# Two mixture-of-experts layers: every expert for every token, or only the two picked experts, with rows sorted through DRAM

## The chip, the cores and the metric

One NeuronCore of a Trainium2 chip (trn2). The metric is device microseconds (us) of the whole kernel. Engines: PE (TensorE, with its weight loads as PEld), DVE (VectorE), ACT (ScalarE), POOL (GpSimd), SP (SyncE, which issues most DMAs). Each engine runs its own queue in order; they meet at semaphores.

## The reference

`x` is (2, 1024, 128) in float32. Four layers in a row, each added to its own input:

```python
x = x + attn_a(layernorm(x))   # causal, ALiBi, 16 heads of 8
x = x + ffn(layernorm(x))
x = x + attn_b(layernorm(x))   # 8 heads of 16 in shifted windows of 64, result doubled
x = x + ffn(layernorm(x))      # the same weights again

def ffn(x):                    # D, H, N, K = 128, 256, 8, 2
    scores = x @ Wr.T + br
    w = softmax(scores)
    idx = top_k(scores + biases_N, K)
    val = take(w, idx); val = val / sum(val)
    h = einsum('md,ndh->nmh', x, Wl1) + bl1           # every expert, 512 columns
    a, b = h[..., :H], h[..., H:]
    y = einsum('nmh,nhd->nmd', silu(a) * b, Wl2) + bl2
    return einsum('mn,nmd->md', ew, y)                # ew: val at the two picks, else 0
```

## The kernel before

The 2048 tokens lie in SBUF as 16 tiles of 128 (`xs`), four tiles are a quad, two quads a batch. The program is unrolled, and every engine has its own list of work. The order comes from written plans: `ORDER` for attention A (8 units of 4 heads and one batch, each with 10 steps of 2 half-steps, `STEPS`), and `B_PLAN` for attention B (16 pairs of windows, 21 steps). A causal mask is POOL's (`mask_of`, L706) and stands in the first three and last three steps of each unit; PE's `weigh_values` (L1533) waits for it, and the next scores stand behind it in PE's queue.

An expert stage (`moe`, L1726 on PE and its twins) takes four quads in turn. A quad has 16 items (`ITEMS`, L154): 8 experts by two halves of 128 hidden columns. In one item PE makes the two 128 x 512 tiles a and b in PSUM from weights as the stationary operand and 512 tokens as the moving one; float32 precision comes from three one-pass products of high and low parts each (L1647 to L1649, weights split once into `w1_hi` and `w1_lo`). ACT takes silu with the bias (L940), DVE adds the bias to b and multiplies (L1287), POOL multiplies with the token's weight for that expert, which is 0 for six of the eight (L735), and PE multiplies with `w2_s` in float32, which the profile shows as two records (L1659), adding all 16 items in one bank. The result is transposed and added to `xs` (L1309). The token weights are spread over partitions by way of DRAM (L635, L647). Norm (L450, L467, `rstd` by POOL at L479), transposes (L484), router (L1590) and the choice of the experts (`route_steps`, L1134 to L1214, 23 narrow DVE instructions for a quad) of the next quad are put between the items of one. The first quad is routed inside the last attention unit (`EARLY`). The last part of attention A for batch 1, transposes and projection (`finish_batch_1`, `ctx_finish`, `project_1`), and the first quad's q, k, v of attention B are also put between items.

SP issues in one queue: loads at the start, stores and loads of the split queries and keys (L592, L602), the row maxima of each half unit (L630, waits for `MAX`), `load_late` and `load_w2` in units 5 and 6, then the expert weights and the output (L652).

## Time and profile before

| | us |
|---|---|
| median of 3 runs (lowest to highest) | 683.16 (681.51 to 687.72) |
| the profiled execution | 684.42 |
| its span, first to last instruction | 682.7 |
| PE, DVE, ACT, POOL busy | 612.2, 454.0, 357.1, 263.0 |

The profiled execution's own time is 1.7 us over its span. Matmuls overlap, so the busy time of PE is not PE at its peak; register, semaphore and DMA-issuing instructions are not counted as busy. In the rows below a line is one group of instructions: line in the code, engine, operation, output <- inputs, shapes, count. What follows "<-" in brackets or after the last bar is what the engine waited for ahead of it.

### The profile page before, as it was taken

To read this page: it belongs to the slowest core of one execution; us is meant where nothing else is said; L and a number is where in the kernel's file an instruction comes from. 1 tells how busy PE (TensorE), PEld (TensorE's weight loads), DVE (VectorE), ACT (ScalarE), POOL (GpSimd) and SP (SyncE) were. 2 spreads that over 40 slices of the span, in tenths; PEclk is the share of its full clock that TensorE was granted. 3 is DMA by queue.
4 is the path that set the end of the run, shared out by engine and by line. 5 is a ranking of instruction groups with operands and counts; after the bars stand their busy time and mean duration, and the time that the engine had idled before them with its cause. 6 is when DMAs were issued, how large, how long until landed. Compare 5 with 4: busy or idle time off the path is not lost. (4 is left out here: it accounts for less than half of the span.)

```text
span 682.7 us, 10782 instructions
## 1 busy us (share of the span) xinstructions
PE 612.2 (90%) x3864; PEld 335.3 (49%) x3864; DVE 454.0 (66%) x847; ACT 357.1 (52%) x668; POOL 263.0 (39%) x303
## 2 busy tenths in 40 slices
PE   1788888888888889899999999988998999999997
PEld 1243333233332322476665666644656666666564
DVE  3887888888887873368475574666986665847432
ACT  1657776777668787624353433445644533435331
POOL 1334213122034441355755546601002546554553
PEclk9997999999999998999999999999999999999999
DMA  6445052063420000300303011000003030030400
GB/s 134 131 116 89 7 161 68 10 101 42 150 62 4 2 2 3 125 0 2 123 1 124 1 70 56 0 1 1 1 2 125 0 99 26 2 123 1 155 17 15
DMA packets 29062, 36.76 MB, mean 54 GB/s; under 512 B 4412, under 2 KB 23492, under 8 KB 28996
## 3 DMA queue, kind: packets, MB, share of 16 engines
q1 hardware_dynamic: 29008, 36.07, 19.5%
q8 instruction: 31, 0.51, 0.3%
q14 instruction: 23, 0.19, 0.1%
HBM read 28.39 MB, written 7.47 MB: 53 GB/s over the span
## 5 line engine op out<-in xcount | busy, mean ns | idle before, releaser
L735 POOL TENSOR_TENSOR hidden<-gated,wide_or_masked 128x512 f32<-128x512 f32 x128 | 166.6, 1306 | 169.6 <-DVE gated L1287 65.9
L1071 DVE TENSOR_REDUCE tile_max<-ps 128x2 f32<-128x1024 f32 (+1 forms) x144 | 171.3, 1222 | 29.7 <-PE ps L1493 23.3
L839 ACT ACTIVATE probs<-ps 128x512 f32<-128x512 f32 (+1 forms) x320 | 155.3, 561 | 58.0 <-PE ps L1514 57.8
L1287 DVE SCALAR_TENSOR_TENSOR gated<-ps,bl_s,silu 128x512 f32<-128x512 f32 x128 | 95.9, 749 | 123.0 <-ACT silu L940 92.0
L940 ACT ACTIVATE silu<-ps,bl_s 128x512 f32<-128x512 f32 x128 | 88.0, 689 | 163.8 <-PE ps L1649 161.2
L1647 PE MATMUL ps<-xn_t_hi,w_lo 128*128 128x512 f32 x256 | 140.3, 548 | 1.2 <-DVE ctx_tok L1095 0.7
L1659 PE MATMUL ps<-hidden,w_s 128*128 128x512 f32 x256 | 130.5, 594 | 0.0
L1514 PE MATMUL ps<-stacked_k_q 54*128 54x512 bf16 (+3 forms) x384 | 84.1, 339 | 20.7 <-ACT probs L839 18.6
L1649 PE MATMUL ps<-xn_t_hi,w_hi 128*128 128x512 f32 x256 | 100.8, 394 | 0.0
L1648 PE MATMUL ps<-xn_t_lo,w_hi 128*128 128x512 f32 x256 | 99.8, 390 | 0.0
L706 POOL TENSOR_SCALAR_AFFINE_SELECT probs<-probs 128x512 f32<-128x512 f32 x64 | 39.9, 636 | 122.3 <-ACT probs L839 122.2
L1533 PE MATMUL ps<-probs,v_ones 128*9 128x512 f32 (+3 forms) x768 | 79.9, 505 | 4.7 <-ACT ctx_s L847 4.7
L1479 PE MATMUL ps<-stacked_k_q 51*128 51x512 bf16 (+3 forms) x384 | 69.2, 333 | 9.0 <-DVE tile_max L1071 5.5
L1514 PEld LDWEIGHTS ps<-stacked_k_q 54*128 54x128 bf16 x384 | 23.3, 94 | 105.1 <-ACT probs L839 90.2
L1647 PEld LDWEIGHTS ps<-xn_t_hi,w_lo 128*128 128x128 f32 x256 | 48.2, 188 | 29.5 <-issue 19.2
L1648 PEld LDWEIGHTS ps<-xn_t_lo,w_hi 128*128 128x128 f32 x256 | 48.4, 189 | 27.7 <-issue 22.0
L1659 PEld LDWEIGHTS ps<-hidden,w_s 128*128 128x128 f32 x256 | 47.3, 188 | 18.7 <-issue 6.2
L1649 PEld LDWEIGHTS ps<-xn_t_hi,w_hi 128*128 128x128 f32 x256 | 48.0, 188 | 11.1
L479 POOL TENSOR_TENSOR rstd<-var_eps,minus_half 128x4 f32<-128x4 f32 x12 | 12.3, 1024 | 44.5 <-DVE var_eps L458 44.0
L1479 PEld LDWEIGHTS ps<-stacked_k_q 51*128 51x128 bf16 x384 | 20.0, 96 | 18.8 <-DVE tile_max L1071 9.5
L1533 PEld LDWEIGHTS ps<-probs,v_ones 128*9 128x9 f32 x768 | 13.5, 89 | 29.0 <-ACT probs L839 12.9
L1493 PE MATMUL ps<-ident_b,causal_s 64*128 64x128 bf16 (+1 forms) x320 | 26.5, 209 | 0.0
(140 smaller groups left out, 635.1 us busy)
## 6 DMA issues: line engine op xcount, KB each, us to landing
wide_or_masked<-expert_weights SPq DMA_DIRECT2D x32, 512.0 KB, 5.8
qk_parts<-scratch SPq DMA_DIRECT2D x48, 128.0 KB, 2.4
stacked_k_q<-qk_parts SPq DMA_DIRECT2D x8, 288.0 KB, 9.9
scratch<-in_wl SPq DMA_DIRECT2D x1, 2048.0 KB, 9.8
stacked_k_q<-qk_parts SPq DMA_DIRECT2D x16, 96.0 KB, 2.7
stacked_k_q<-qk_parts SPq DMA_DIRECT2D x8, 192.0 KB, 5.5
w_s<-in_wl SPq DMA_DIRECT2D x2, 512.0 KB, 5.0
x_rolled<-in_x SPq DMA_DIRECT2D x2, 256.0 KB, 5.3
```

The source lines that it names most:

```text
L735: nc.gpsimd.tensor_tensor(hidden[:, k % 3, :], gated[:, k % 2, :], ew_wide[f_index % 2][:, i // 2, :], ALU.mult).then_inc(s_hid, 1)
L839: nc.scalar.activation(probs[:, k % PROBS, h, 0:w], ps[:, ring2_bank(entry), 0:w], ACT.Exp, scale=A_SCALE).then_inc(s_ring2_read, 1)
L940: nc.scalar.activation(silu_s[:, k % 2, :], ps[:, 2 * (k % 2), :], ACT.Silu, bias=bl1_s[:, n, half:half + 1]).then_inc(s_silu, 1)
L1071: nc.vector.tensor_reduce(dst, src, AX.X, ALU.max, negate=True).then_inc(s_ring1_read, 1)
L1287: nc.vector.scalar_tensor_tensor(out=gated[:, k % 2, :], in0=ps[:, 2 * (k % 2) + 1, :], scalar=bl1_s[:, n, 2 + half:3 + half], in1=silu_s[ ...
L1479: ins = nc.tensor.matmul(ps[:, bank + g, at:at + w], q_rows[b][rows, i // QT, pair, i % QT * P:(i % QT + 1) * P], k_rows[b][rows, pair, ke ...
L1514: ins = nc.tensor.matmul(ps[:, ring2_bank(entry), at:at + w], k_rows[b][rows, 2 * hg + l, j * P:(j + 1) * P], q_rows[b][rows, c, 2 * hg + ...
L1533: ins = nc.tensor.matmul(ps[32 * h:32 * h + VCOLS, 6, q:q + w], v_s[:, b * TILES + j, hg * GROUP + h, :], probs[:, k % PROBS, h, at:at + w ...
L1647: nc.tensor.matmul(dst, w_lo, v_hi, start=start, stop=False)
L1648: nc.tensor.matmul(dst, w_hi, v_lo, start=False, stop=False)
L1649: return nc.tensor.matmul(dst, w_hi, v_hi, start=False, stop=stop)
L1659: nc.tensor.matmul(ps[:, y_bank(k // len(ITEMS)), :], w2_s[:, n, half, :], hidden[:, k % 3, :], start=False, stop=i == len(ITEMS) - 1).the ...
```

## The change

Each batch of 1024 tokens is one dispatch; there are four (two batches, two layers). All of a batch is normed and routed first. A product with a strictly triangular matrix of ones and products with a matrix of ones count, for each token, the earlier tokens that picked the same expert (`count_ranks`); 12 DVE instructions (`slot_steps`) turn this into a row number for each pick, with every expert's rows beginning at a multiple of 128, and into the expert of each of 23 blocks. POOL scatters the normed rows to these places in DRAM (16 indirect transfers of 128 rows), SP loads the 23 x 128 rows back in four pieces, and each block is put through one expert: its rows are turned and are now the stationary operand, and the weights, at an address from a register, the moving one. Biases are products of three bf16 parts with ones. SP stores each block's result, POOL gathers each token's two result rows (16 indirect transfers), and DVE adds both, each times its weight, to `xs` (`combine`). Rows of DRAM that belong to no pick are zeros from a fill in the first layer (3 MB, issued by SP in attention unit 1) and older rows in the second. The hidden tile is now tokens by columns and is turned before the second product. The POOL multiplication and the spreading of weights through DRAM go.

The biases are split on POOL in unit 6 (4 instructions). Batch 0 is routed and scattered in the last attention unit; the rest of attention A for batch 1 stands ahead of the first block instead of between items. Core of the diff:

```diff
+BLOCKS = (PICKS * TOKENS + EXPERTS * (P - 1)) // P        # 23
+PAIR_BLOCKS = BATCH * BLOCKS
+CHUNKS = [(0, 3), (3, 8), (8, 15), (15, BLOCKS)]
+BESIDE_LAST = {1: [("NSTATS", QUADS)], 2: [("NSTATS", QUADS + 1)], 3: [("NORMALISE", QUADS)],
+               5: [("TURN", QUADS), ("NORMALISE", QUADS + 1)], 7: [("TURN", QUADS + 1), ("ROUTER", QUADS)],
+               8: [("ROUTER", QUADS + 1)], 9: [("ROUTE_ALL", 0)], 12: [("EXP", 0)], 13: [("RANK", 0)],
+               14: [("SLOTS_ALL", 0), ("SCATTER", 0)], 15: [("WEIGH_ALL", 0)]}
+def moe_plan(m):
+    d, g = 2 * m, (1 + 2 * m) * QUADS
+    beside = {-2: [("NORMALISE", g + 2)], -1: [("TURN", g + 2), ("NORMALISE", g + 3)],
+              0: [("ROUTER", g + 2), ("TURN", g + 3)], 1: [("ROUTER", g + 3)]}
...
+    beside[6] = [("RANK", d + 1)]
+    beside[7] = beside[8] = [("SLOTS", d + 1)]
+    beside[9] = [("SLOTS", d + 1), ("SCATTER", d + 1)]
+    beside[10] = beside[11] = [("WEIGH", d + 1)]
+    beside[BLOCKS - 2] = [("LOAD", d + 1)]
+    beside[BLOCKS + 1] = [("GATHER", 2 * d), ("GATHER", 2 * d + 1)]
+    beside[33], beside[39] = [("COMBINE", 2 * d)], [("COMBINE", 2 * d + 1)]
...
+    plan = [("LOAD", d)]
+    if m == 0:
+        plan += [("FINISH", 0), ("FINISH", 1), ("FINISH", 2), ("NSTATS", g + 2), ("FINISH", 3), ("NSTATS", g + 3)]
...
+    for step in range(-2, PAIR_BLOCKS + 1):
+        for kind, ahead in (("XT", 2), ("UP", 1), (None, 0), ("HT", 0), ("DOWN", -1)):
...
+    plan += [("GATHER", 2 * d + 2), ("GATHER", 2 * d + 3)]
+    if m == 1:
+        plan += [("COMBINE", 2 * d + 2), ("COMBINE", 2 * d + 3)]
 def b_plan():
...
+              13: [("NORMALISE", g + 1), ("TURN", g + 1)], 14: [("ROUTER", g + 1), ("ROUTE_ALL", 2)],
+              15: [("EXP", 2), ("RANK", 2), ("SLOTS_ALL", 2), ("SCATTER", 2)],
+              16: [("WEIGH_ALL", 2)], 17: [("NSTATS", g + 2)]}
...
+                if n == 3:
+                    sp.wait_ge(s_zeros, 1)
+                    for d in range(BATCH):
+                        sp.dma_start(xd[d].rearrange("(t p) d -> p t d", p=P),
+                                     zeros[:].unsqueeze(1).to_broadcast([P, BLOCKS, DIM])).then_inc(s_zeroed[d], 16)
...
+            def scatter(d):
...
+                for t in range(BTILES):
+                    for k in range(PICKS):
+                        nc.gpsimd.indirect_dma_start(xd[b], bass.IndirectOffsetOnAxis(ap=slot_s[:, b, k, t:t + 1], axis=0),
+                                                     xn[:, b * BTILES + t, :], None).then_inc(s_scattered[b], 16)
...
+            def load_experts(d, part):
+                lo, hi = (0, BLOCKS // 2) if part == 0 else (BLOCKS // 2, BLOCKS)
+                pe.wait_ge(s_experts, d + 1)
+                _, values = nc.values_load_multi_w_load_instructions(
+                    block_expert[0:1, d % 2, lo:hi], engines=[mybir.EngineType.PE], min_val=0, max_val=EXPERTS - 1,
+                    bass_reorder=False)
...
+            def up(k):
...
+                nc.tensor.matmul(dst, ones_s[0:PARTS, :], flat(of_expert(bias_rows, k)[:, :, 0:2 * HID]), start=True, stop=False)
+                pe.wait_ge(s_lo, k + 1)
+                nc.tensor.matmul(dst, xh[:, n, :], flat(of_expert(w1_lo, k)), start=False, stop=False)
+                nc.tensor.matmul(dst, xh[:, n, :], flat(of_expert(w1_hi, k)), start=False, stop=False)
+                nc.tensor.matmul(dst, xl[:, n, :], flat(of_expert(w1_hi, k)), start=False, stop=True).then_inc(s_up, 1)
+            def turn_hidden(k):
...
+                for f in range(2):
+                    ins = nc.tensor.transpose(ps[:, 4, f * P:(f + 1) * P],
+                                              hidden[:, k % 2, f * P:(f + 1) * P], ident_s[:])
...
+            def down(k):
...
+                nc.tensor.matmul(dst, ones_s[0:PARTS, :], flat(of_expert(bias_rows, k)[:, :, 2 * HID:BIAS_COLS]),
+                                 start=True, stop=False)
+                for f in range(2):
+                    ins = nc.tensor.matmul(dst, hidden_t[:, k % 2, f, :], flat(of_expert(w2_s, k)[:, :, f, :]),
+                                           start=False, stop=f == 1)
```

On ACT a block costs four copies: the turned rows' high part (128 columns) and silu (256 columns), the turned hidden tile (256) and the result (128). On DVE it costs the low part (128 columns) and the product of silu and b (256).

## Rows read from the trace of the kernel before

**Rows 1.** The stages: us, busy us of PE, PEld, DVE, ACT, POOL (instructions), PE clock, DMA, GB/s.
```profile
253.00:283.10 30.10, 24.75 (x179) 8.20 (x179) 9.09 (x44) 22.08 (x48) 6.97 (x14) 0.89 0.02 4
283.10:448.00 164.90, 161.77 (x642) 107.64 (x643) 100.99 (x216) 65.35 (x96) 91.64 (x74) 1.00 0.15 52
448.00:519.40 71.40, 63.13 (x574) 36.92 (x574) 52.98 (x159) 38.56 (x76) 3.02 (x3) 0.95 0.01 1
519.40:677.70 158.30, 155.68 (x582) 102.58 (x581) 91.30 (x180) 59.54 (x86) 86.15 (x67) 1.00 0.18 59
677.70:682.70 5.00, 0.67 (x5) 0.42 (x4) 0.69 (x1) 0.58 (x1) 0.00 (x0) 1.00 0.19 52
```

**Rows 2.** The page's costliest groups: busy us, mean ns of one, idle us before them.
```profile
L735 POOL TENSOR_TENSOR hidden<-gated,wide_or_masked 128x512 f32<-128x512 f32 x128 | 166.6, 1306 | 169.6 <-DVE gated L1287 65.9
...
L1287 DVE SCALAR_TENSOR_TENSOR gated<-ps,bl_s,silu 128x512 f32<-128x512 f32 x128 | 95.9, 749 | 123.0 <-ACT silu L940 92.0
L940 ACT ACTIVATE silu<-ps,bl_s 128x512 f32<-128x512 f32 x128 | 88.0, 689 | 163.8 <-PE ps L1649 161.2
...
L1659 PE MATMUL ps<-hidden,w_s 128*128 128x512 f32 x256 | 130.5, 594 | 0.0
...
L479 POOL TENSOR_TENSOR rstd<-var_eps,minus_half 128x4 f32<-128x4 f32 x12 | 12.3, 1024 | 44.5 <-DVE var_eps L458 44.0
```

**Rows 3.** PE's timeline: start us, us until the last one's end.
```profile
300.03 0.60 PE L484 MATMUL ps<-ident_s,x_normed 128*128 128x128 f32 x4
300.38 0.48 PE L1647 MATMUL ps<-xn_t_hi,w_lo 128*128 128x512 f32 x1
...
302.71 1.05 PE L1555 MATMUL ps<-attn_a_weights,ctx_t 128*128 128x128 f32 x8
303.60 0.96 PE L1590 MATMUL ps<-wr_s,x_normed_t 128*128 128x8 f32 x8
304.41 0.48 PE L1647 MATMUL ps<-xn_t_hi,w_lo 128*128 128x512 f32 x1
...
306.34 0.79 PE L1647 MATMUL ps<-xn_t_hi,w_lo 128*128 128x512 f32 x1
...
308.58 0.79 PE L1647 MATMUL ps<-xn_t_hi,w_lo 128*128 128x512 f32 x1
```

**Rows 4.** Groups by line of the whole span, two of 128 columns.
```profile
L1353 DVE TENSOR_TENSOR b_o<-ps,b_rec 128x128 f32<-128x128 f32 x16 | 4.6, 285 | 0.3
...
L986 ACT COPY b_ot<-ps 128x128 f32<-128x128 f32 x16 | 4.4, 274 | 1.9 <-PE ps L1789 1.9
```

**Rows 5.** SP's timeline: issues of transfers, first stores and maxima.
```profile
22.90 15.98 SPq L592 DMA_DIRECT2D qk_parts<-scratch  x24
...
70.65 16.08 SPq L630 DMA_DIRECT2D stacked_k_q<-max_t  x4
```

**Rows 6.** DVE's timeline: first and last of the 16 picking instructions.
```profile
265.34 0.19 DVE L1145 TENSOR_TENSOR route<-ps,br_s 128x32 f32<-128x32 f32 x1 [1.19 <-PE ps L1590]
...
268.58 0.19 DVE L1192 TENSOR_TENSOR route<-route 128x32 f32<-128x32 f32 x1
```

**Rows 7.** POOL's timeline: the first and last mask of the last unit's second half.
```profile
275.73 0.64 POOL L706 TENSOR_SCALAR_AFFINE_SELECT probs<-probs 128x512 f32<-128x512 f32 x1 [14.42 <-ACT probs L839]
...
279.64 0.63 POOL L706 TENSOR_SCALAR_AFFINE_SELECT probs<-probs 128x512 f32<-128x512 f32 x1 [0.25 <-ACT probs L839]
```

**Rows 8.** The page's DMA issues: KB each, us to landing.
```profile
qk_parts<-scratch SPq DMA_DIRECT2D x48, 128.0 KB, 2.4
```

**Rows 9.** The timeline of the end: last copy, last store.
```profile
677.76 0.58 ACT L949 COPY y_s<-ps 128x512 f32<-128x512 f32 x1 [3.48 <-PE ps L1659]
...
679.81 1.40 SPq L652 DMA_DIRECT2D out_x<-x_rolled  x3
```

**Rows 10.** DMA by 0.6 us from 190 to 215 us: the load of w2.
```profile
GB/s 0 0 0 0 0 0 0 0 0 0 0 0 0 0 0 10 3 51 110 303 344 362 325 174 21 20 0 0 0 0 0 0 0 0 0 0 0 0 0 0
```

**Rows 11.** DVE's groups of the first expert stage: one narrow instruction.
```profile
L1173 DVE SCALAR_TENSOR_TENSOR route<-route 128x32 f32<-128x32 f32 x3 | 3.8, 1267 | 0.1
```

More of the change, by code:

```diff
@@ L221, in build @@
 def build(nc, x, w_q, w_k, w_v, w_proj, b_proj, select, b_in_wt, b_in_b, b_in_b_t, b_out_wt, b_out_b,
-          wr_t, br, wl1, bl1_t, wl2, bl2, biases, ident, ident_bf, causal, key_rows,
-          head_mask, order, out):
+          wr_t, br, wl1, bl1, wl2, bl2, biases, ident, ident_bf, causal, key_rows,
+          head_mask, order, before, rank_consts, out):
     with ExitStack() as ctx:
@@ L719, in _ @@
                     mask_of(u, n // 2)
-                if kind == "S2" and u == UNITS - 1 and EARLY.get(n) == "NORM":
-                    norm_pool(pool, QUADS)
+                if kind == "S2" and u == UNITS - 2 and n == 2:
+                    split_biases()
+                if kind == "S2" and u == UNITS - 1:
+                    for piece in BESIDE_LAST.get(n, []):
+                        dispatch(*piece)
                 if kind == "S2" and w_piece_at(u, n) is not None:
@@ L896, in _ @@
                         nc.scalar.copy(hi, raw).then_inc(s_whi, 1)
-                    early = EARLY.get(n) if u == UNITS - 1 else None
-                    if early == "TURN":
-                        norm_copy(act, QUADS, 0, EARLY_BANKS[0])
-                    if early == "ROUTER_EXP":
-                        router_exp(QUADS, 0)
-                    if early == "WEIGHTS":
-                        ew_copy(0, EARLY_BANKS[0])
+                    if u == UNITS - 1:
+                        for piece in BESIDE_LAST.get(n, []):
+                            dispatch(*piece)
                 if kind == "MAX":
@@ L972, in b_exp @@
+            moe(0)
             def b_exp(p):
@@ L1237, in _ @@
                     project_0(n)
-                early = EARLY.get(n) if kind == "S2" and u == UNITS - 1 else None
-                if early == "NORM":
-                    norm_dve(dve, chain, QUADS)
-                if early == "ROUTER":
-                    dve.wait_ge(s_w, W_ALL)
-                    for _ in x_low_steps(QUADS, 0):
-                        pass
-                    route(QUADS, 0, EARLY_BANKS[1])
+                if kind == "S2" and u == UNITS - 1:
+                    for piece in BESIDE_LAST.get(n, []):
+                        dispatch(*piece)
             def b_v(c):
@@ new lines, in moe @@
+            def moe(m):
+                for kind, n in MOE_PLANS[m]:
+                    if kind == "FINISH" and n >= 2:
+                        project_1(n - 2)
+                    if kind == "XT":
+                        low_rows(n)
+                    if kind == "UP":
+                        gate(n)
+                    if kind == "B_K_MASK":
+                        b_k_mask(n // 2, K_DVE[2 * (n % 2):2 * (n % 2) + 2])
+                    if kind == "B_V":
+                        b_v(n)
+                    dispatch(kind, n)
@@ L1605, in _, with dispatch @@
+            def dispatch(kind, n):
+                if kind == "TURN":
+                    turn_quad(n)
+                if kind == "ROUTER":
+                    router(n)
+                if kind == "RANK":
+                    count_ranks(n)
             for kind, u, n in ORDER:
@@ new lines, in _ @@
+                if kind == "S2" and u == UNITS - 1:
+                    for piece in BESIDE_LAST.get(n, []):
+                        dispatch(*piece)
+            pe.wait_ge(s_ring1_read, N_RING1)
+            experts = {}
+            def load_experts(d, part):
[4 more added lines that the diff above has]
+                    bass_reorder=False)
+                for i, v in enumerate(values):
+                    experts[d, lo + i] = bass.ds(v, 1)
@@ new lines, in of_expert, with turn_rows @@
+            def of_expert(tile, k):
+                return tile[:, experts[divmod(k, BLOCKS)]]
+            def turn_rows(k):
+                d, i = divmod(k, BLOCKS)
+                for j, (lo, _) in enumerate(CHUNKS):
+                    if i == lo:
+                        pe.wait_ge(s_rows_in[d % 2][j], 16 * (d // 2 + 1))
+                if k:
+                    pe.wait_ge(s_lo, k)
+                nc.tensor.transpose(ps[:, 3, 0:P], block_rows[d % 2][:, i, :], ident_s[:]).then_inc(s_bt, 1)
```

886 lines of the change are left out of this document (493 added, 393 removed).

## The prediction

> **What bounds the kernel now.** I read the table of stretches first, then the costliest groups, then the timelines around the places that the change touches. The two expert stages take 164.9 and 158.3 us of the 682.7 us span and PE is busy for 98% of them; the attention stage B between them takes 71.4 us with DVE busy for 53.0 and PE for 63.1 [rows 1]. The groups say the same: DVE, ACT and POOL each do one thing per item, 0.75, 0.69 and 1.31 us long, 128 times, and ACT and POOL stand idle for about as long as they work, while L1659 on PE has no idle time ahead of it [rows 2]. One item starts 2.24 us after the one before (306.34 to 308.58) [rows 3]: six one-pass products at 0.23 us and one two-pass product at about 0.86. So 128 items are 287 us of the 323, and the rest is norm, router and transposes on PE. A cut of PE's work in this stage is a cut of the time, as long as nothing else takes over.
>
> **The new work, one block.** PE now turns rows (1 transpose), does the bias product and three 512-column products, turns the hidden tile (2), and does a bias product and two 128-column f32 products. From rows: four transposes in a row take 0.35 us, and alone with other weights before and behind them more, so 3 x 0.12 = 0.36; the 512-column products 4 x 0.23 = 0.92; eight 128-column records (four f32 products) take 0.89, so two products 0.44; a short bias product 0.1; changes between kinds 0.13 [rows 3]. That is 1.95 us on PE. There are 4 dispatches of 23 blocks, always, whatever the router says: 92 blocks of 128 rows (11,776 rows for 8192 picks, where the old kernel pushed 2048 tokens through 8 experts twice, 32,768). 92 x 1.95 = 179 us against 287. ACT does four small copies a block: 0.27 us at 128 columns [rows 4], 0.69 at 512 [rows 2], so about 0.41 at 256: 1.36 us plus four handovers, under 1.95 but not by much. DVE has two, about 0.7 us.
>
> **The register addresses.** Seven products of a block read a weight at an address that PE's sequencer works out. No row shows a register instruction. Bound below: 0, since the sequencer runs ahead of the array. Bound above: I count two register instructions for each of seven products; the nearest row on PE is the router's: eight products with their eight weight loads in 0.81 us, 0.05 us an instruction [rows 3]; twice that for each of the 14 and nothing hidden is +1.4 us. I take +0.15 (most of it hidden behind 0.23 us products): 2.10 us a block. Beside it, 92 expert numbers are loaded into registers, 11 or 12 in a row with PE waiting: bounds 0 and 0.43 us each (an SP transfer's issue is 0.67 [rows 5], a read of on-chip memory is less); I take 0.2, the narrow DVE instruction's time [rows 6], 18 us in all. The Trainium skill, "Runtime: NRT & Kernel Launch", section "Instruction fetch mechanics", speaks against such loads: a round trip of about 200 ns for each register; as an estimate that is 18 us too, and no row here shows one.
>
> **The scatter ahead of the first block.** Batch 0 is now routed whole inside the last attention unit. The old 16 instructions from the scores to the sum of both picks start from 265.34 to 268.58, 0.22 apart [rows 6]. New: the second quad's router puts the start at 267; 16 at 0.26 (twice as wide) to 271.2; the count products, about 16 at 0.1 behind half-step 13, to 273.4; 8 more DVE instructions to 275.5. Then POOL issues 16 indirect transfers. They stand in POOL's queue ahead of the causal masks, the first of which ran at 275.73 [rows 7]. One transfer's issue cost t is in no row: bound below, 0.67 us, an issue of SP's [rows 5]; above, 1.31, POOL's longest row [rows 2], and 2.4 if each had to land first. I take 1.1, nearest to POOL's own small arithmetic at 1.02 [rows 2]. So the first mask starts at 275.5 + 17.6 = 293.1. From mask to the end of the context it was 275.73 to 283.1, 7.4 us, and all of it hangs behind the mask (weighing step 7 must run before PE issues step 9's scores): 300.5 in place of 283.1.
> Then the projection of batch 1, once hidden between items, stands ahead of block 0 in every queue: two turns 0.8, three copies 1.8, a projection 0.9, four 512-column DVE additions 2.8, eighteen narrow DVE instructions 3.4, handovers 0.6: 10.3 us. First up product at 310.7, 27.6 us later than before. The row loads (issued when the scatter has landed, about 296) are covered by it.
>
> **Expert stage 0.** 46 x 2.10 = 96.6. Beside it on PE: three turned quads 1.1, two routers 1.6, counting 1.6, the first q, k, v of stage B 4.9: 9.2. The second batch's row load stands in SP's queue behind the store of block 19, and PE wants its row two steps early: a wait of a landing, 2.4 [rows 8], plus issue, 3. Registers 4.6, filling the pipeline 3. Sum 116.4 (was 164.9). Scatter and gathers here are hidden: 16 x 1.1 = 17.6 us of POOL against 9 and 15 steps of 2.1.
>
> **Stage B** was 71.4. DVE has the combination of batch 1 (16 instructions of about 0.29 [rows 4]), 36 instead of 23 routing instructions, done in one piece, and a norm more: some 11 us on an engine busy for 53 of 71; I take +9. The scatter of dispatch 2 can start only in the 16th of 21 steps: 17.6 + 2.4 landing + 3 for the row load + 1 to the first product = 24 us against 11 us of B that is left: +13. Sum 93.4.
>
> **Expert stage 1**: 96.6 + 3.9 + 3 + 4.6 + rest 0.5 = 108.6 (was 158.3).
>
> **The end** was 5.0: last product to last store [rows 9]. Now: copy 0.3, store 2.4, 16 gathers 17.6, landing 2.4, additions 0.6, output 2.9: 26.2.
>
> Sum of the span: 310.7 + 116.4 + 93.4 + 108.6 + 26.2 = 655.3 us; with the 1.7 us around it, 657 us against the profiled execution's 684.42, itself 1.3 above the median 683.16. In general: span = 462 + 92p + 48(t - 1.1), p us a block, t us an indirect transfer of which 48 of 128 stand open. The even point is p = 2.40.
>
> Three smaller edits at nothing. The zero fill of 3 MB is issued on SP ahead of the maxima of the fourth half unit, some 13 us before they are ready [rows 5]; 512-byte rows reached 350 GB/s [rows 10], so 9 us, covered; at 143 GB/s it would be 22 and cost 7. Splitting the biases on POOL delays masks by up to 5 us once, bounds 0 and +4. The multiplication on POOL goes: with it a DVE instruction of 0.19 us [rows 6] took 1.27 beside POOL's [rows 11], a gain of up to 10 us a stage, but DVE was not last there, so 0.
>
> **The rivals.**
> 1. PE's sequencer becomes the bound (the slower side): the register instructions can't be hidden, because PE also stops at a semaphore several times a block and can't run ahead. It decides from p = 2.40, that is +0.45 us over the array's 1.95, 0.03 us for each of 14. With +0.85, p = 2.8: 462 + 258 + 1.7 = 721 us. For it: nothing in the trace shows this price. Against: 16 plain instructions in 0.81 us. Chance 0.19.
> 2. Indirect transfers in series, t = 2.4: +62 us, 719 us. Against: 24 of SP's are issued in 16.0 us, 0.67 apart, while each lands after 2.4 [rows 5, 8]. The Trainium skill, "DMA: Bandwidth & Descriptors", section "Anatomy of one DMA", puts about 2 us fixed on each transfer issued from GpSimd; it calls it completion latency, so it adds to the last of 16, as in my sum; by its formula in series the sum would be 707, an estimate. Chance 0.05.
> 3. ACT sets the pace, its 1.36 us and handovers making 2.3 us a block: 675 us. Chance 0.12.
> 4. Everything cheap: t = 0.7, p = 1.95: 462 + 179 - 19 + 1.7 = 624 us. Chance 0.14.
>
> **How the numbers follow.** My forecast, 657 us (own range 635 to 675), gets 0.50. About 1% is what a measurement of this kernel can tell from no change, so faster means under 676: my case, the fourth and half of the third, 0.67; within 1%: 0.08, from the third and the low end of the first; slower 0.25, from the first and second. The range of 618 to 722 reaches to the fourth and the first.
>
> **What would show it.** PE's up products 2.0 to 2.2 us apart by block; a stretch of 15 to 20 us in the last attention unit where DVE, ACT and PE all wait for POOL; first block near 310; about 24 us between the last product and the end. Wrong if the spacing is over 2.4, if PE's queue itself is the releaser between matrix products, or if POOL's indirect issues are not near 1.1 us.

## The result

| kernel | us, median (range) | profiled span | clock of the span |
|---|---|---|---|
| before | 683.3 (681.5 to 687.7) | 682.7 | 0.98 |
| after | 801.7 (791.3 to 813.0) | 811.2 | 0.79 |

The ratio is 1.163 [1.149, 1.178]: slower, where the prediction had 657 us, faster, and a range of 618 to 722. An execution more than 1.5% above the fastest of its kernel counts as slow: medians are of all executions, ratios compare the fast ones alone, and the execution after that is profiled here, of 813.0 us, is a slow one. The change does what it says, 92 blocks against 128 items, and in both expert stages PE is still the last engine. But the two stages together take 335.7 us where the old ones took 323.2 [rows 1] and the prediction gave them 225.0.

The stages of the kernel after, in the columns of [rows 1]: the last part of attention A with the first scatter up to the first up product, expert stage 0, stage B, the wait for the second scatter, expert stage 1, the end.
```profile
260.00:327.00 67.00, 33.89 (x228) 14.42 (x220) 20.75 (x92) 23.77 (x51) 28.06 (x34) 0.67 0.13 39
327.00:492.20 165.20, 145.94 (x632) 93.89 (x632) 52.64 (x180) 59.90 (x193) 32.62 (x34) 0.76 0.14 41
492.20:590.30 98.10, 74.23 (x593) 43.35 (x592) 65.35 (x208) 38.28 (x74) 26.76 (x28) 0.81 0.05 17
590.30:611.30 21.00, 0.92 (x2) 0.37 (x2) 4.30 (x17) 1.81 (x3) 10.68 (x11) 0.50 0.36 104
611.30:781.80 170.50, 154.96 (x590) 98.29 (x590) 44.88 (x146) 56.63 (x186) 30.59 (x32) 0.68 0.15 42
781.80:811.20 29.40, 0.00 (x0) 0.00 (x0) 5.09 (x16) 0.27 (x1) 15.26 (x16) 0.54 0.20 56
```
The number to see is the third from the end of each line. TensorE's granted clock was 1.00 in both expert stages before [rows 1]; now it is 0.76 and 0.68, a mixture of its two levels, 2.4 GHz (1.00) and 1.2 GHz (0.50). DVE, ACT and POOL are busy for 18 to 36% of a stage.

PE's waits over the whole span (us, times, longest), after:
```profile
PE ps L1855 <- issue: 32.8, 8, 5.3
PE ps L1845 <- DMA block_rows<-expert_rows: 22.0, 3, 15.2
PE ps L1687 <- POOL probs L804: 19.5, 2, 18.5
```
"issue" ahead of L1855, a half dispatch's first bias product, is the load of 11 or 12 expert numbers into PE's registers. The line that loads them, after:
```profile
L1829 PEldq FUSED_REGOPS  x92: 146/146/165, 323.7 to 740.3; - x92
L1829 PEldq SEQ_ASSERT  x92: 18/18/28, 323.9 to 740.5; - x92
L1829 PEldq TENSOR_LOAD <-block_expert x8: 1332/2778/3042, 322.1 to 734.2; - x8
```
A load takes 2.8 us in the middle, and then every value is tested to lie in 0 to 7, 0.146 + 0.018 us each. PE stands still for most of it: eight stops, 4.1 us each.

POOL's timeline of the first scatter, which stands ahead of the causal masks (L804), after:
```profile
282.40 1.19 POOL L828 DMA_INDIRECT expert_rows<-x_normed,slot  x1 [14.78 <-DVE slot L1327]
283.90 0.98 POOL L828 DMA_INDIRECT expert_rows<-x_normed,slot  x1 [0.31 <-issue]
...
301.59 0.96 POOL L828 DMA_INDIRECT expert_rows<-x_normed,slot  x1 [0.30 <-issue]
302.56 1.81 POOL L804 TENSOR_SCALAR_AFFINE_SELECT probs<-probs 128x512 f32<-128x512 f32 x3
```
An indirect transfer costs POOL 0.96 + 0.30 = 1.26 us, and the masks start at 302.56 where they started at 275.73 [rows 7].

Last, one block on PE at the full clock, products and then weight loads (PEld), after:
```profile
394.13 0.27 PE L1845 MATMUL ps<-ident_s,block_rows 128*128 128x128 f32 x1
394.34 0.38 PE L1855 MATMUL ps<-expert_bias_rows,ones 3*128 x1
394.65 0.50 PE L1857 MATMUL ps<-w_lo,block_t_hi 128*128 x1
...
396.68 0.38 PE L1855 MATMUL ps<-expert_bias_rows,ones 3*128 x1
```
```profile
394.33 0.09 PEld L1855 LDWEIGHTS ps<-expert_bias_rows,ones 3*128 3x128 bf16 x1 [0.17 <-issue]
394.65 0.19 PEld L1857 LDWEIGHTS ps<-w_lo,block_t_hi 128*128 128x128 f32 x1 [0.23 <-issue]
394.76 0.19 PEld L1858 LDWEIGHTS ps<-w_hi,block_t_hi 128*128 128x128 f32 x1
...
395.76 0.09 PEld L1878 LDWEIGHTS ps<-expert_bias_rows,ones 3*128 3x128 bf16 x1 [0.17 <-issue]
```
A block takes 2.34 us (394.34 to 396.68). The load of L1858 goes ahead while the product of L1857 still runs, the usual overlap. The loads into and out of the bias product, which is 3 rows deep among products 128 rows deep, stand idle first. At first this looked like the price of the register addresses, which sit on the same instructions. At half clock a block takes 4.12 us (341.09 to 345.21 by the same line).

### The profile page after: what moved, and what is told of

It reads as the page before. It is cut to its first block, busy times and chain, and to the rows that moved or that the text cites. A ratio compares the mean times of both kernels' runs of the same rounds, so it can differ in the third digit from the quotient of the medians.

```text
span 811.2 us, 12331 instructions
## 1 busy us (share of the span) xinstructions
PE 619.6 (76%) x3927; PEld 331.3 (41%) x3928; DVE 393.0 (48%) x911; ACT 352.9 (44%) x872; POOL 224.1 (28%) x308
## 4 chain that ended last, share of the span: by engine, by line
PE 61%; issue 14%; POOL 8%; ACT 7%; DVE 4%; DMA 3%; SPq 2%; POOLq 0%; ACTq 0%; DVEq 0%
PE ps L1881 9%; PE ps L1687 9%; PE ps L1857 6%; PE ps L1668 6%; ACT probs L954 5%; PE ps L1855 5%; POOL expert_rows L828 4%; PE ps L1859 4%; PE ps L1858 4%; PE ps L1866 3%; POOL block_rows L838 3%; PE ps L1633 3%; PE ps L1878 2%; PE ps L1845 2%; PE ps L1762 1%
## 5 line engine op out<-in xcount | busy, mean ns | idle before, releaser
L1467 DVE TENSOR_TENSOR hidden<-ps,silu 128x256 f32<-128x256 f32 x92 | 39.0, 424 | 156.2 <-PE ps L1866 83.4
L838 POOL DMA_INDIRECT block_rows<-expert_results,slot x64 | 61.0, 953 | 164.0 <-DMA expert_results<-y_s 145.2
L828 POOL DMA_INDIRECT expert_rows<-x_normed,slot x64 | 62.3, 974 | 143.9 <-DVE slot L1327 85.5
L1668 PE MATMUL ps<-stacked_k_q 54*128 54x512 bf16 (+3 forms) x384 | 84.0, 340 | 22.5 <-ACT probs L954 18.6
L1687 PE MATMUL ps<-probs,v_ones 128*9 128x512 f32 (+3 forms) x768 | 82.4, 520 | 24.3 <-POOL probs L804 19.5
L1881 PE MATMUL ps<-w_s,hidden_t 128*128 x368 | 83.4, 362 | 0.0
L1855 PE MATMUL ps<-expert_bias_rows,ones 3*128 x92 | 44.4, 482 | 32.8 <-issue 32.8
L804 POOL TENSOR_SCALAR_AFFINE_SELECT probs<-probs 128x512 f32<-128x512 f32 x64 | 39.7, 634 | 104.2 <-ACT probs L954 104.2
L1460 DVE TENSOR_TENSOR block_t_lo<-ps,block_t_hi 128x128 fp32r<-128x128 f32 x92 | 26.7, 290 | 83.0 <-ACT block_t_hi L1044 82.8
L1668 PEld LDWEIGHTS ps<-stacked_k_q 54*128 54x128 bf16 x384 | 23.2, 94 | 107.1 <-ACT probs L954 87.7
L1881 PEld LDWEIGHTS ps<-w_s,hidden_t 128*128 128x128 f32 x368 | 62.2, 240 | 7.9
L1857 PE MATMUL ps<-w_lo,block_t_hi 128*128 x92 | 58.0, 631 | 0.0
L1859 PE MATMUL ps<-w_hi,block_t_lo 128*128 x92 | 46.1, 501 | 0.0
L1858 PE MATMUL ps<-w_hi,block_t_hi 128*128 x92 | 45.9, 499 | 0.0
L1866 PE MATMUL ps<-ident_s,hidden 128*128 128x128 f32 x184 | 45.1, 336 | 0.0
```

Source lines behind the costliest of these rows:

```text
L828: nc.gpsimd.indirect_dma_start(xd[b], bass.IndirectOffsetOnAxis(ap=slot_s[:, b, k, t:t + 1], axis=0), xn[:, b * BTILES + t, :], None).then ...
L838: nc.gpsimd.indirect_dma_start(block_rows[b][:, k * BTILES + t, :], None, yd[b], bass.IndirectOffsetOnAxis(ap=slot_s[:, b, k, t:t + 1], ax ...
L1668: ins = nc.tensor.matmul(ps[:, ring2_bank(entry), at:at + w], k_rows[b][rows, 2 * hg + l, j * P:(j + 1) * P], q_rows[b][rows, c, 2 * hg + ...
L1687: ins = nc.tensor.matmul(ps[32 * h:32 * h + VCOLS, 6, q:q + w], v_s[:, b * TILES + j, hg * GROUP + h, :], probs[:, k % PROBS, h, at:at + w ...
L1855: nc.tensor.matmul(dst, ones_s[0:PARTS, :], flat(of_expert(bias_rows, k)[:, :, 0:2 * HID]), start=True, stop=False)
L1857: nc.tensor.matmul(dst, xh[:, n, :], flat(of_expert(w1_lo, k)), start=False, stop=False)
```

## The experiments

Three questions: what takes the clock down and keeps it there, what makes a block 2.33 us, and what is left when both are mended. Beside the medians, two numbers of each profile are used; a profile is of one execution, whose time stands beside the median, and it is often the fastest of its kernel. "Blocks" is the time from the first to the last block's up product in stage 0 and stage 1. "Half" is the time at half clock in these two stretches, worked out from their mean granted clock c and length as 2 x (1 - c) x length. The kernel before ran at 685.3 to 685.9 us beside all of them.

| run | us | of the profile, us | blocks, stage 0 / 1 | half, us |
|---|---|---|---|---|
| after | 801.7 | 813.0 | 157 / 165 | 78 + 107 |
| after again | 800.4 | 799.9 | 151 / 155 | 60 + 77 |
| static experts | 748.8 | 732.2 | 137 / 115 | 52 + 11 |
| no bounds | 756.9 | 757.0 | 141 / 132 | 53 + 40 |
| filler before loads | 780.3 | 786.4 | 151 / 137 | 31 + 7 |
| scatter after masks | 783.9 | 788.6 | 149 / 155 | 54 + 77 |
| early loads | 748.9 | 753.4 | 127 / 141 | 25 + 68 |
| static, warm | 723.5 | 709.4 | 125 / 109 | 33 + 4 |
| all together | 720.5 | 702.0 | 117 / 114 | 8 + 10 |
| block filler | 792.5 | 783.0 | 150 / 144 | 39 + 31 |
| no bias | 706.1 | 702.9 | 111 / 106 | 31 + 36 |
| warm stage B | 708.1 | 709.0 | 124 / 111 | 25 + 3 |
| full rows | 730.2 | 732.7 | 121 / 116 | 32 + 29 |
| full rows, together | 670.2 | 670.3 | 98 / 94 | 3 + 4 |
| full rows, no idle products | 668.7 | 668.3 | 98 / 96 | 3 + 8 |
| full rows, static | 678.5 | 678.8 | 101 / 95 | 13 + 9 |

**The stops.** Theory A: the eight stops, and the waits for rows, take the clock down, and the blocks are slow to win it back. Rival B: the blocks' own short products keep it down, stops or not. The first run takes every register away.
```diff
-                _, values = nc.values_load_multi_w_load_instructions(...)
-                for i, v in enumerate(values):
-                    experts[d, lo + i] = bass.ds(v, 1)
+                for i in range(lo, hi):
+                    experts[d, i] = slice(i * EXPERTS // BLOCKS, i * EXPERTS // BLOCKS + 1)
```


> Leaves out that the experts are chosen by the data: block i of a pair takes expert i*8/23 as a constant, so PE loads no register and computes no address; every transfer, product and copy stays. Theory A (the clock is lost because PE is brought to rest again and again for the register loads, and a block at half speed is slow to win it back): the 33 us of stops go, the granted clock in the two expert stages goes from .76 and .68 to over .9, a block takes 2.1 us, and the kernel about 665 us (801.7 less 33, less about 75 of half clock, less some 20 of register work). Rival B (the block's own short products and three-row bias products keep the clock low, stops or not): the clock stays near .7 and only the stops and register work go, about 750 us.

748.8 us, ratio 1.076 [1.068, 1.083], what rival B expected, but not by its road: stage 1 ran at a clock of 0.95. Stage 0 stayed at 0.81: entered at half clock behind the 18.5 us wait for the masks, it rested 3.5 us for rows and 2.1 for a norm. And the block still took 2.33 us, not 2.1: 92 x 0.23 = 21 us of the gap to theory A's 665. So A's cause held in the profiled execution, its size did not, and the registers' addresses turned out to cost nothing that shows in a block. The other three executions took 741 to 757 us at mean clocks of 0.84 to 0.82, where the profiled one had 0.86: with no register load left, some still lost more of the clock.

The second run leaves out only the test of the values.
```diff
-                    bass_reorder=False)
+                    bass_reorder=False, skip_runtime_bounds_check_because="...")
```


> The registers are loaded as before, only without the runtime test that each value lies in 0 to 7 (146 + 18 ns for each of 92 values in the trace). Direct effect: 92 x 0.164 = 15 us off the eight stops. Theory A: shorter stops cost the clock somewhat less, 775 to 787 us. Rival B: the clock does not depend on the stops, 787 us.

756.9 us, below both expectations: some 44 us for 15 us of tests. PE's waits ahead of the first bias products of the halves fell by more than the tests, from 32.8 and 35.4 us in the changed kernel's two profiles to 9.3. The rest is clock, half for 93 us where those two have 185 and 137.

The third covers the stops instead of shortening them.
```diff
+                for f in range(24):
+                    nc.tensor.matmul(ps[:, 2, :], ident_b[:], wide, start=True, stop=True)
                 pe.wait_ge(s_experts, d + 1)
                 _, values = nc.values_load_multi_w_load_instructions(
```


> 24 idle products of 512 columns (0.23 us each at full clock, 5.5 us in all) into a bank that nobody reads are queued ahead of each of the eight register loads, nothing is taken away. Theory A with a queue of PE that holds them while the loads run: PE does not come to rest, the clock stays, and 11 us of extra products buy back most of the 80 us of half clock: about 740 us. Theory A without such a queue: the stops stay and follow the filler, 8 x 5.5 = 44 us are added: about 845 us. Rival B: the clock is as low as it was, 810 to 850 us.

780.3 us, ratio 1.140 [1.134, 1.146]: 44 us of work were added and the kernel became 21 us faster. Half clock fell to 38 us. The longest stop was 2.7 us instead of 5.3, so the queue hides only part of a load, and the time lies between theory A's two cases.

> The sixteen indirect transfers of the first scatter are issued when the attention's masks are done, not ahead of the last of them. The 18.5 us in which PE waits for those masks go, but the scatter then lies between the attention and the first block: 801.7 less 0 to 8, 794 to 802 us. If the wait behind the scatter is also what costs the clock at the start of stage 0, up to 15 us more: 785 us.

```diff
-               14: [("SLOTS_ALL", 0), ("SCATTER", 0)], 15: [("WEIGH_ALL", 0)]}
+               14: [("SLOTS_ALL", 0)], 15: [("WEIGH_ALL", 0)]}
...
-        plan += [("FINISH", 0), ...
+        plan += [("SCATTER", 0), ("FINISH", 0), ...
```
783.9 us, ratio 1.136 [1.131, 1.141]. The wait for the masks is gone, a wait of 14.9 us for the rows has come, and the first up product is only 4 to 9 us earlier. The time is that of the second case (785), but not by its cause: half clock in stage 0 is 54 us, hardly less than the 60 in the second profile of the changed kernel.

**The same stops in the kernel before.** One load of twelve tested registers, used by nobody, at the head of each of its eight quads.
```diff
                 pe.wait_ge(s_ew_c, f + 1)
...
+                nc.values_load_multi_w_load_instructions(spare[0:1, 0:12], engines=[mybir.EngineType.PE], min_val=0,
+                                                         max_val=7, bass_reorder=False)
```


> The kernel before the change, with one load of twelve tested registers (whose values nobody uses) at the head of each of its eight quads of expert work: eight stops of PE of about 4.1 us, 33 us, in the stages where its clock was 1.00. Theory A (a stop of this length takes the clock down, in any kernel): the granted clock of the two expert stages falls to about .8 and the kernel takes 750 us or more. Theory A with a quick recovery for 512-column products: 725 to 735 us. Rival C (the stop costs its own length and nothing else): 716 us.

725.3 us, ratio 1.061 [1.053, 1.069], the second case of theory A. Of the 40 us, 26.7 are PE's idle time at the eight stops. The clock around one of them, windows in the columns of [rows 1], kernel before with stops:
```profile
330.00:335.00 5.00, 2.16 (x9) 1.14 (x7) 0.75 (x1) 0.56 (x1) 3.85 (x5) 1.00 0.55 156
335.00:340.00 5.00, 5.00 (x14) 3.14 (x13) 1.72 (x6) 1.38 (x2) 2.36 (x4) 0.66 0.71 266
340.00:345.00 5.00, 5.00 (x18) 2.91 (x16) 2.39 (x9) 1.85 (x3) 3.36 (x3) 1.00 0.01 2
```
A stop does take the clock down, in this kernel too, but around this one it was at half for 0.34 x 2 x 5 = 3.4 us only, and the old items had it back. So it was at five of the eight stops; at two it was 6.9 us, and at one the clock stayed. That is 31 us at half, 4 of them inside the stops, and the other 27 cost half of their length: with the 26.7, the 40 us. What the clock costs is therefore the number of stops times how long it stays at half around each, and that differs between the kernels by a factor of three to four: the changed kernel spent 185 and 137 us at half for some twelve rests, 11 to 15 us each, against 31 for eight. The Trainium skill, "TensorE: Matmul & The Clock Gate", section "HAM oscillation — how this bites in real kernels", describes waits between short groups of products that throttle PE again and again; this trace agrees, with the clock at half around seven of eight stops.

**Where the loads stand.** No test, and the registers of a half loaded behind the up products of a block shortly before it.
```diff
...
+                if i == BLOCKS // 2 - 2:
+                    load_experts(d, 1)
+                if i == BLOCKS - 2 and d % 2 == 0:
+                    load_experts(d + 1, 0)
```


> No runtime test of the values, and the registers of a half are loaded right behind the up products of the block but one before it, while those products run and their gate is awaited anyway, not ahead of the half's first product. Theory A (stops cost their own length and the clock behind them): the last 9 us of stops in the run without tests go, and with them some 10 to 20 us of half clock: 735 to 745 us. Rival: the address registers of each block are what counts, the loads' place does not: 750 to 757 us.

748.9 us: theory A's direction, but 4 us above its interval, just under the rival's, and with executions from 732 to 780 us it decides neither. Its trace has the clearest case of a clock that does not come back. Windows from 5 us after the start of stage 1, early loads:
```profile
580.00:590.00 10.00, 10.00 (x39) 7.63 (x37) 2.22 (x8) 2.65 (x8) 0.00 (x0) 0.50 0.01 2
590.00:600.00 10.00, 10.00 (x29) 6.15 (x29) 3.05 (x13) 5.26 (x12) 0.00 (x0) 0.50 0.07 20
600.00:610.00 10.00, 10.00 (x46) 6.33 (x46) 2.65 (x9) 3.01 (x10) 0.00 (x0) 0.50 0.05 13
610.00:620.00 10.00, 10.00 (x30) 5.91 (x30) 3.40 (x13) 2.95 (x10) 1.02 (x1) 0.50 0.07 21
```
PE's own column is full, nothing stops it, and the clock is at half for 40 us on end.

Now every long rest is taken out of the expert stages, once with constant experts and once with the whole computation.
```diff
+                if i == 0 and d % 2 == 0:
+                    for f in range(36 if d == 0 else 40):
+                        nc.tensor.matmul(ps[:, 2, :], ident_b[:], wide, start=True, stop=True)
...
-    beside[BLOCKS - 2] = [("LOAD", d + 1)]
+    beside[BLOCKS - 4] = [("LOAD", d + 1)]
```


> Constant experts again (leaves out that the data choose them; no register is used), with the first scatter behind the masks, the row load two blocks earlier, and 36 and 40 idle products of 512 columns where PE waits for the scattered rows ahead of each expert stage. It takes every long rest of PE out of the expert stages. Theory A: both stages run at the full clock from their first blocks, 46 blocks in about 97 us each, and the kernel takes 685 to 700 us, against 749 for the constant experts alone. Rival B (short products lose the clock): clock below .85 in the stages, 725 us or more.

> The whole computation: registers loaded early and without the test, first scatter behind the masks, row load two blocks earlier, idle products in the waits ahead of the two stages. Theory A: full clock in most of both stages, 2.3 us a block with its address registers: 92 x 0.2 = 18 us above the constant experts of this call, 700 to 720 us. Rival B: 740 us or more. In neither case below the 683 us of before.

723.5 us, ratio 1.059 [1.051, 1.067], and 720.5 us, ratio 1.052 [1.043, 1.062]. 81 of the 118 us of loss are recovered. In the profiled execution of the second, 18 us of half clock are left, as theory A said; in that of the first it is 37, with a clock of 0.87 in stage 0. Both are the fastest of their four. The second's executions spread from 702 to 733 us, with mean clocks of the span from 0.916 to 0.866, which is 78 us more at half clock in the slowest (2 x 0.134 x 731.6 against 2 x 0.084 x 700.3). So the long rests are not all of it: with them gone, these blocks still leave the clock at half in some executions. The first missed its interval by 23 us, 21 of which are the 2.1 us a block that it assumed, and came within 2 us of rival B's. A block takes 2.33 us in both: register addresses cost nothing that shows, and 2.33 us has another cause.

**The blocks.** Theory A, refined: transposes and three-row products load PE lightly. Rival D: how long the half clock lasts has nothing to do with the blocks.
```diff
+                nc.tensor.matmul(ps[:, 2, :], ident_b[:], wide, start=True, stop=True)
                 nc.tensor.matmul(dst, ones_s[0:PARTS, :], ...
```


> The changed kernel with one idle product of 512 bf16 columns in each of the 92 blocks, stops and register loads as they are. Direct cost 92 x 0.23 = 21 us. Theory A (the clock comes back slowly because the blocks' transposes and three-row products load PE lightly, where the 512-column products of the kernel before brought it back in 3 us): half clock after a stop shrinks, the stages' mean clock rises from .72 to over .85, and the kernel is faster in spite of the added work, 765 to 785 us. Rival D (how long the half clock lasts has nothing to do with what the blocks compute): the clock stays, 820 to 830 us.

```diff
-                nc.tensor.matmul(dst, ones_s[0:PARTS, :], flat(of_expert(bias_rows, k)[:, :, 0:2 * HID]), start=True, stop=False)
...
-                nc.tensor.matmul(dst, ones_s[0:PARTS, :], flat(of_expert(bias_rows, k)[:, :, 2 * HID:BIAS_COLS]),
-                                 start=True, stop=False)
```


> Leaves out both bias products of each block (three rows deep, 512 and 128 columns). Their time at the full clock is 0.32 + 0.15 us, 92 x 0.47 = 43 us, and nearly twice that at half. Theory A with the three-row products as the light load: the clock comes back sooner, more than 70 us go, under 735 us. Rival D: the time of the products at the clock of each moment, 50 to 60 us, 740 to 752 us.

> The changed kernel itself, unaltered, beside the two runs above on one chip: how far its own executions lie apart, and the time against which they are read. Theory A: the length of each half-clock stretch varies from execution to execution, so times spread over 10 us or more (791 to 813 in the first four) where the kernel before spreads over 5.

The unaltered kernel gave 800.4 us (796.3 to 808.8), ratio 1.164 [1.159, 1.169]. The filler gave 792.5 (783.0 to 831.3): 92 products more and 8 us less, in range neither of A nor of D. In the profiled execution, of 783 us, half clock fell to 70 us as A wanted, but the slowest of the four had a mean clock of 0.793, as low as the changed kernel's: the run decides nothing. Leaving the bias products out gave 706.1, ratio 1.030 [1.027, 1.034], 94 us less: under theory A's 735, as it said, and 34 us below the lowest that rival D allows. At the full clock its blocks are 1.48 us apart in place of 2.33, which is 78 of the 94 us. Two products with 640 columns between them, some 0.29 us by [rows 3], had cost 0.85.

> The kernel with all remedies together, and 12 idle products of 512 columns ahead of each of the three turns of stage B at which PE waits for the norm (4.0, 2.5 and 1.3 us in its trace, with q, k and v products at half clock behind each). If stage B's 101 us (71 before) come from the clock: 90 us, and the kernel 708 to 714 us. If they come from DVE, which is busy for 67 of the 101 us against 53 of 71 and works at the same speed at any clock of PE: 99 us or more, 718 to 725 us.

```diff
+                if 2 * QUADS < g < 3 * QUADS:
+                    for f in range(12):
+                        nc.tensor.matmul(ps[:, MISC, :], ident_b[:], wide_b, start=True, stop=True)
                 norm_pe(pe, g)
```
708.1 us, ratio 1.027 [1.021, 1.032], but the time is not stage B's: from stage 0's last up product to B's last product it was 104 us, with 101 in the run without the filler, 103 in the changed kernel. The total lies where the first case expected it while the stretch itself is not shorter; its four runs (701 to 717) overlap those of the other kernel (702 to 733), and I read nothing into the difference. Nor does it show that the clock is not stage B's cost: PE's waits for the norm fell from 9.0 to 2.4 us, but the mean clock from stage 0's last product to B's last was 0.79, against 0.82 without the filler, so the run did not make the change that it was to test.

**Three rows among 128.** The bias tile gets 128 rows, 125 of them zeros; the bytes in each partition are the same, and so are the columns.
```diff
-        bias_rows = sb("expert_bias_rows", [PARTS, EXPERTS, BIAS_COLS], BF16)
+        bias_rows = sb("expert_bias_rows", [P, EXPERTS, BIAS_COLS], BF16)
...
+                chain.add(nc.gpsimd.memset(bias_rows[:].rearrange("p e c -> p (e c)").bitcast(F32), 0.0))
...
-                nc.tensor.matmul(dst, ones_s[0:PARTS, :], ...
+                nc.tensor.matmul(dst, ones_s[:], ...
```


> The changed kernel with its bias products 128 rows deep in place of 3 (the other 125 rows of the bias tile are zeros, the weights all ones), same columns, same registers, same stops. Theory E (what costs is the change between 3 and 128 rows: PE's weight load stands 0.17 to 0.23 us idle at each, and leaving both products out took a block from 2.33 to 1.48 us where their own columns are 0.28): a block takes 1.77 us at the full clock, 92 x 0.56 = 52 us go at full and more at half, about 730 us. Rival F (the register address or the change between bf16 and f32 costs it): 2.33 us a block still, 790 to 800 us.

730.2 us, ratio 1.066 [1.061, 1.072], as theory E said. PE's weight loads, full rows:
```profile
353.44 0.10 PEld L1856 LDWEIGHTS ps<-expert_bias_rows,ones 128*128 128x128 bf16 x1
353.55 0.19 PEld L1858 LDWEIGHTS ps<-w_lo,block_t_hi 128*128 128x128 f32 x1
353.76 0.19 PEld L1859 LDWEIGHTS ps<-w_hi,block_t_hi 128*128 128x128 f32 x1
...
354.57 0.10 PEld L1879 LDWEIGHTS ps<-expert_bias_rows,ones 128*128 128x128 bf16 x1
...
355.23 0.10 PEld L1856 LDWEIGHTS ps<-expert_bias_rows,ones 128*128 128x128 bf16 x1
```
No load stands idle any more. Type and register address are what they were; only the rows differ, and a block takes 1.79 us (353.44 to 355.23) instead of 2.33. The Trainium skill, "TensorEngine Tiling (Array Packing)", section "Key Properties", says that a change of tiling mode drains TensorE. That a 3-row product among 128-row ones is such a change is my reading; the idle loads of the kernel after, 0.17 and 0.23 us around L1855, agree with it. The clock comes back sooner too. Windows around one stop, full rows:
```profile
360.00:365.00 5.00, 1.50 (x4) 1.28 (x5) 0.00 (x0) 0.00 (x0) 3.78 (x5) 0.56 0.17 56
365.00:370.00 5.00, 5.00 (x25) 4.19 (x25) 2.74 (x12) 2.32 (x8) 3.78 (x5) 0.75 0.20 66
370.00:375.00 5.00, 5.00 (x36) 4.46 (x35) 2.13 (x7) 3.25 (x12) 3.80 (x4) 1.00 0.30 92
```
The stops are no shorter than before (39.7 us in all, against 32.8 and 35.4), and half clock in the stages is 61 us in place of 137 to 185. The four executions lie within 6 us (727 to 733), where the changed kernel's first four spread over 22.

> Full-row bias products and all remedies (early loads of the registers without test, scatter behind the masks, earlier row load, idle products ahead of both stages). Theory E: 720 less 52 us, 660 to 672 us, faster than the 685 of before. Rival F: 710 to 725 us.

> The same without the idle products. Theory A (the rest ahead of a stage costs the clock of its first blocks): both stages start at half clock, 5 to 20 us slower than with them, 670 to 690 us. If full-row blocks bring the clock back by themselves within some blocks, the difference is under 8 us.

> Full-row bias products and constant experts (leaves out that the data choose them): no register work at all. If the address registers hide behind the products even at the shorter block, the spacing of blocks at full clock is the same 1.77 us with and without them; if they had been hidden only by the slack of the three-row products, it is smaller here. Time: 730 less 33 us of stops less some 20 us of clock, 675 to 685 us.

With the remedies the kernel takes 670.2 us, ratio 0.980 [0.977, 0.984]; without the idle products 668.7, ratio 0.976 [0.971, 0.981]. Both compute everything and beat both kernels, the one before by 15 and 17 us (685.6 beside them), some 2%. The spread is gone too: six executions of the first lie between 668.8 and 673.6 us, at mean clocks of 0.895 to 0.902, where the same remedies with three-row products gave 702 to 733. The idle products are not needed: stage 1 starts at half clock and has the full one 5.7 us later (536.0 to 541.7), so A's "5 to 20 us" failed and the other reading of that expectation held. Constant experts with the stops gone but the scatter in its old place give 678.5, ratio 0.990 [0.987, 0.994], with the same 1.79 us a block: the addresses are hidden even at the shorter block.

## Why the prediction was wrong

The sum was 655.3 us of span against 811.2. Term by term (after less predicted): first up product 327.0 against 310.7, +16.3; stage 0 +48.8; stage B with its wait 119.1 against 93.4, +25.7; stage 1 +61.9; end +3.2. The second profiled execution of the kernel after (799.9 us, span 798.1) has +20.7, +42.7, +24.3, +52.0 and +3.1: its stages are 16 us shorter, with 48 us less at half clock.

**Expert stages, +110.7.** Three errors.
- The block. "That is 1.95 us on PE", plus 0.15 for registers. It is 2.33: 92 x 0.23 = +21 us. The step that failed is the bias products: the sum has 0.46 us for them (0.23 for the 512-column one, "a short bias product 0.1", and "changes between kinds 0.13"), and the two products and the changes around them cost 0.85, of which 0.54 goes when they are 128 rows deep. Without the 0.15 for registers, which measured nothing, the block would have missed by 0.38. I bounded the registers from both sides but not this, though the trace of before had a row of it: an 8-row product (L1675) stands once in each quad of its experts, 16 records for 8 two-pass products. PE's weight loads around one, before:
```profile
289.96 0.29 PEld L1675 LDWEIGHTS ps<-ew_t,bl_s 8*128 8x128 f32 x2 [0.36 <-issue]
291.01 0.30 PEld L1659 LDWEIGHTS ps<-hidden,w_s 128*128 128x128 f32 x2 [0.76 <-issue]
```
  Idle before it and idle behind it, where the loads of L1659 stand idle 0.07 us on the mean in that stage. The register addresses, taken at 0.15 with a rival up to 0.85, cost 0.
- The register loads, 18 us by 0.2 us a value, were 32.8 us of stops, 0.36 a value: 0.24 for the load (2.8 us for 11 or 12) and 0.16 for the runtime test, less what PE's queued work covers. The sum itself holds only 4.6 in each stage, 9.2 of the 18, so it is 23.6 short here. I had them as time only, not as rests.
- The clock, which the sum took at 1.00 because [rows 1] showed it so. No term and no rival had it, and this is the step that cost most. What is left of the 110.7 after 21, 23.6 and 1 for row waits is about 65 us. As an estimate, 185 us at half clock, of which 15 are PE's idle time, at 4.12 us a block instead of 2.33 cost 170 x (1 - 2.33 / 4.12) = 74. In the second profiled execution the same two numbers are 46 and 55. So the clock is the largest term in both.

The even point of 2.40 us a block was right in form and useless: the block at full clock was below it and the kernel still 118 us slower.

**Before the first block, +16.3.** DVE had the slots ready at 282.4, not 275.5 (+7), for the most part because attention A itself ran late. Its score products (L1514 before, L1668 after) are 1.5 us behind those of before until POOL splits the biases, and 6.0 behind after it. POOL's timeline there, after:
```profile
228.68 0.71 POOL L809 CAST expert_biases_parts<-expert_biases 8x640 bf16<-8x640 f32 x1
229.47 1.40 POOL L811 TENSOR_TENSOR expert_biases_rest<-expert_biases,expert_biases_parts 8x640 f32<-8x640 f32 x1
230.93 0.71 POOL L813 CAST expert_biases_parts<-expert_biases_rest 8x640 bf16<-8x640 f32 x1
231.71 1.39 POOL L815 TENSOR_TENSOR expert_biases_parts<-expert_biases_rest,expert_biases_parts 8x640 bf16<-8x640 f32 x1
233.06 1.80 POOL L804 TENSOR_SCALAR_AFFINE_SELECT probs<-probs 128x512 f32<-128x512 f32 x3
```
The split takes 4.4 us ahead of the masks; PE then waits 1.0 us for the masks and 1.9 for the next row maxima, 4.5 us lost in all. The prediction named this ("bounds 0 and +4") and took 0; the zero fill, also taken at 0, cost nothing that shows. The other terms: 16 transfers took 1.26 us each, not 1.1 (+3); from mask to first up product it was 24.4 us, not 17.6 (+7), at a mean clock of 0.57 (303.3 to 327.0) behind the 18.5 us wait that the prediction had foreseen. The place and the queue order were right.

**Stage B, +25.7.** The wait behind the second scatter was 21 us against 13 forecast. B itself took 98 us, 18 more than forecast and 27 more than before, and 94 to 99 in every variant. DVE is busy for 65.4 us in it against 53.0 [rows 1]. PE is busy for 74.2 of the 98.1 us against 63.1 of 71.4 [rows 1], so 11 of the 27 us are busy time, at a mean clock of 0.81 against 0.95, which is 37 us at half against 7; the other 16 are idle time. PE's longest waits in stage B, after (492.3 to 590.3):
```profile
PE ps L564 <- DVE x_normed L543: 9.0, 4, 3.8
PE ps L1982 <- DVE b_o L1510: 4.7, 3, 1.9
PE ps L1772 <- DVE b_o L1510: 3.1, 1, 3.1
```
And before (448 to 519.4):
```profile
PE ps L484 <- DVE x_normed L467: 1.5, 1, 1.5
...
PE ps L1789 <- DVE b_o L1353: 0.9, 1, 0.9
```
The rows of batch 1 are gathered only in this stage (494.8 to 514.8 on POOL), then combined and normed quad by quad, with PE waiting for the norm. Both DVE and the clock are in the 27 us; what either would give back when mended was not measured.

**The end** (+3.2) is the dearer transfer, 16 x 1.26 = 20.2 us. ACT (1.3 us a block) and DVE did not set the pace, as forecast: PE waited for them 3.0 and 0.7 us in the two stages. Rival 1 named the right engine, by a price that measured nothing; rivals 2 to 4 played no part. The chance of a faster kernel, by the parts named for it, adds up to 0.70 and not 0.67. The transfers do overlap: they are issued 1.26 apart and land after 2.2 and 2.5 us.

**What stays open.** A stop takes the clock down, and blocks with three-row products are slow to bring it back; both were shown, the second also by the spread of the executions, which went when the rows were full. Whether the light load of these products or the pauses around them do the latter was not told apart: full rows remove both at once.

## What to carry to other kernels

When a change cuts PE's work into short pieces, price the clock as a term of its own: count PE's rests, and take from a run how long the new work leaves the clock at half behind each. Keep register loads out of PE's stream, or small, untested and behind products that run. And keep all products of a chain at the same number of rows: 125 rows of zeros cost one 2.2 us fill on POOL, behind which attention A ran some 2 us later, and saved 0.54 us a block.

## What the runs showed of the hardware

- A 3-row product between 128-row ones: its weight load and the next one stand idle 0.17 and 0.23 us; two such products cost 0.85 us a block against 0.31 at 128 rows (1.79 less 1.48).
- PE can be fully occupied for 40 us with no rest and be granted 1.2 GHz throughout; the same program spent 185 and 137 us at half clock in two executions, and its times spread over 22 us (791 to 813) where the kernel before spreads over 6 (681.5 to 687.7). With the same blocks at full rows they spread over 6 (727 to 733).
- Loading 11 or 12 registers on PE from on-chip memory: 2.8 us, 0.24 a value, and 0.16 for the test of its range. Using it as an address: nothing measurable beside 0.23 us products.
- An indirect transfer of 128 rows takes POOL 1.26 us from one issue to the next and lands after 2.2 to 2.5 us (medians).
